# The gates of a sixteen-expert router by eight-largest and match-replace

**Trace summary.** How to read it: one execution, slowest core, us unless ns; L and a number is a source line. 1 busy time by engine, 2 the same in 40 slices (tenths; PEclk the granted TensorE clock), 3 DMA queues, 4 the chain that set the end, 5 groups by cost and what they waited for, 6 DMA issues and landing times.

```text
span 676.4 us, 7888 instructions
## 1 busy us (share of the span) xinstructions
PE 555.1 (82%) x2918; PEld 232.3 (34%) x2944; DVE 408.7 (60%) x728; ACT 291.2 (43%) x499; POOL 112.8 (17%) x101
## 2 busy tenths in 40 slices
PE   5979998867858999897996489663688797998996
PEld 2323443433324433343331223221133234444442
DVE  1587777689754322857766551689554415765775
ACT  2443411132624444444444436687334352652552
POOL 4200000103360000244354700000000000122023
PEclk9799999969968999898998599866779795997999
DMA  5298650192000000000000000000000000000000
GB/s 171 62 225 199 159 147 1 39 398 100 1 28 0 1 1 1 0 2 0 1 0 1 0 1 0 0 1 0 0 1 0 1 1 0 1 0 16 0 1 16
DMA packets 6198, 26.71 MB, mean 39 GB/s; under 512 B 1354, under 2 KB 2922, under 8 KB 4178
## 3 DMA queue, kind: packets, MB, share of 16 engines
q1 hardware_dynamic: 6162, 26.22, 13.5%
HBM read 25.53 MB, written 0.69 MB: 39 GB/s over the span
## 4 chain that ended last, share of the span: by engine, by line
PE 56%; DVE 22%; issue 10%; DMA 4%; POOL 3%; ACT 3%; SPq 1%; DVEq 0%; POOLq 0%; ACTq 0%
PE ps L573 6%; PE ps L575 6%; PE ps L574 6%; PE ps L919 4%; PE ps L929 3%; PE ps L671 3%; PE ps L920 3%; PE ps L932 3%; DVE early L1993 3%; PE ps L731 2%; DMA work<-i_rows 2%; PE ps L587 2%; POOL work L1636 2%; PE ps L841 1%; PE ps L869 1%
## 5 line engine op out<-in xcount | busy, mean ns | idle before, releaser
L1722 DVE TENSOR_TENSOR work<-work 128x512 bf16<-128x512 f32 x96 | 74.9, 789 | 43.6 <-ACT work L1578 23.8
L1578 ACT ACTIVATE work<-ps,f_sb 128x512 f32<-128x512 f32 x64 | 43.7, 686 | 41.8 <-PE ps L575 41.8
L1993 DVE TENSOR_REDUCE early<-ps 128x4 f32<-128x308 f32 x96 | 40.2, 475 | 25.3 <-PE ps L877 18.5
L1636 POOL TENSOR_TENSOR work<-work 128x512 bf16<-128x512 f32 x24 | 25.0, 1040 | 163.1 <-DVE work L2217 124.7
L573 PE MATMUL ps<-xn,arena 128*128 128x512 bf16 x124 | 50.1, 404 | 0.7 <-issue 0.2
L574 PE MATMUL ps<-xn_lo,arena 128*128 128x512 bf16 x125 | 49.6, 397 | 0.8 <-issue 0.7
L575 PE MATMUL ps<-xn,arena 128*128 128x512 bf16 x123 | 49.6, 404 | 0.2
L1684 POOL TENSOR_TENSOR work<-work 128x512 f32<-128x512 f32 x28 | 39.3, 1403 | 52.5 <-DVE work L2158 51.7
L1432 ACT ACTIVATE work<-ps 77x512 f32<-77x512 f32 x64 | 34.4, 588 | 28.7 <-PE ps L920 28.7
L671 PE MATMUL ps<-work,early 78*32 78x512 bf16 x640 | 41.6, 380 | 3.9 <-DVE work L1814 3.4
L919 PE MATMUL ps<-work,early 128*77 128x512 bf16 x96 | 40.2, 419 | 2.9 <-ACT work L1421 2.7
(11 more groups left out here) (334 smaller groups left out, 1110.0 us busy)
## 6 DMA issues: line engine op xcount, KB each, us to landing
work<-i_rows SPq DMA_DIRECT2D x20, 640.0 KB, 5.3
arena<-f3big SPq DMA_DIRECT2D x1, 4096.0 KB, 23.9
arena<-f SPq DMA_DIRECT2D x1, 3076.0 KB, 12.9
f_sb<-f SPq DMA_DIRECT2D x1, 1160.0 KB, 8.7
arena<-att SPq DMA_DIRECT2D x1, 772.5 KB, 4.3
early<-f SPq DMA_DIRECT2D x1, 514.5 KB, 14.2
x<-xT SPq DMA_DIRECT2D x2, 256.0 KB, 3.5
outT<-x SPq DMA_DIRECT2D x2, 256.0 KB, 2.0
```

The lines of the kernel that those rows point to most:

```text
L1578: A.activation(hid2[:, n % 4, :], PSQ[n % 4], ACT.Relu, bias=F3("b1")[:, n:n + 1]).then_inc(relu3.sem, 1)
L1636: P.tensor_tensor(out, src, high(src), ALU.subtract).then_inc(sem, 1)
L1722: ins = V.tensor_tensor(out, src, high(src), ALU.subtract)
L1993: V.tensor_reduce(nmx[:, b, t, HG * g:HG * g + HG], score_bank(b, u)[:, 0:HG * M].rearrange("p (h m) -> p h m", h=HG), AX.X, ALU.max, nega ...
```

**Old kernel.**

| quantity | before |
|---|---|
| median of 3 runs | 680.66 us |
| lowest and highest | 678.06, 682.77 us |
| the profiled execution's own time | 678.55 us |
| its span in the trace | 676.4 us |
| mean granted TensorE clock | 0.899 |
| PE busy | 555.1 us (82%) |
| DVE busy | 408.7 us (60%), 728 instructions |
| ACT busy | 291.2 us (43%) |
| POOL busy | 112.8 us (17%) |
| chain that ended last | PE 56%, DVE 22%, issue 10%, DMA 4% |

**Task.**

```python
probs = jax.nn.softmax(xt @ router_w.T, axis=-1)
topk_p, topk_i = jax.lax.top_k(probs, TOP_K)          # TOP_K = 4 of 16
gate = jnp.zeros_like(probs).at[jnp.arange(xt.shape[0])[:, None], topk_i].add(topk_p)
up_r = jnp.einsum('th,reh->tre', xt, routed_up)
act = jax.nn.gelu(up_r, approximate=False) * gate[:, :, None]
routed = jnp.einsum('tre,rhe->th', act, routed_down)
```

**Change tried.** For router 0 alone, the probabilities of each block of 128 tokens are written beside four sentinels of -1. An eight-largest operation per block finds the largest values in order; those past the fourth are overwritten with -1, so that they match the sentinels. A match-replace operation per block puts zero in place of the first match of each of the eight values, and the probabilities less this copy are the gates. Image 1's gates are now computed in one piece at the third slice (j == 2) of image 0's loop. The constant of just-under-one factors shrinks from 256 to 64 columns and stays in use for router 1.

```diff
@@ -221,7 +221,10 @@
         kl = piece(M, bf16)
         sel_shift = piece(H * M, bf16).rearrange("p (h m) -> p h m", h=H)
         nmx = piece(B * NT * H).rearrange("p (b t h) -> p b t h", b=B, t=NT)
-        just_under = piece(256)
+        just_under = piece(64)
+        probs = piece(NT * 20).rearrange("p (t e) -> p t e", t=NT)
+        chosen = piece(NT * 20).rearrange("p (t e) -> p t e", t=NT)
+        largest = piece(NT * 8).rearrange("p (t e) -> p t e", t=NT)
 
         base[0], at[0] = f0_sb, 0
         vf = sb("vf", [M, B, D])
@@ -2089,16 +2092,29 @@
                     dve.wait_ge(*lg_exp.after(r, b))
                     link(V.tensor_reduce(g4[:, 1, :], ex, AX.X, ALU.add))
                     link(V.reciprocal(g4[:, 2, :], g4[:, 1, :]))
+                    if r == 0:
+                        link(V.tensor_tensor(probs[:, :, 0:16], ex, tok(2), ALU.mult))
+                        for t in range(NT):
+                            last = V.max(out=largest[:, t, :], in_=probs[:, t, 0:16])
+                        link(last)
+                        link(V.memset(largest[:, :, topk:8], -1.0))
+                        for t in range(NT):
+                            last = V.match_replace(out=chosen[:, t, :], in_to_replace=largest[:, t, :],
+                                                   in_values=probs[:, t, :], imm_value=0.0)
+                        link(last)
+                        V.tensor_tensor(gates_of(r, b)[:, :, 0:16], probs[:, :, 0:16], chosen[:, :, 0:16], ALU.subtract
+                                        ).then_inc(gate_ready.sem, 1)
+                        return
                     link(V.tensor_tensor(p, ex, tok(2), ALU.mult))
                     pj = p.unsqueeze(2).broadcast_to([128, NT, ne, ne])
                     pe_ = p.unsqueeze(3).broadcast_to([128, NT, ne, ne])
-                    if r < 2:
-                        under = just_under.rearrange("p (e j) -> p e j", e=16)[:, 0:ne, 0:ne]
+                    if r == 1:
+                        under = just_under.rearrange("p (e j) -> p e j", e=8)
                         link(V.tensor_tensor(cmp2, pe_, under.unsqueeze(1).broadcast_to([128, NT, ne, ne]), ALU.mult))
                     else:
                         V.tensor_tensor(cmp1, pj, pe_, ALU.is_gt)
                         link(V.tensor_tensor(cmp2, pj, pe_, ALU.is_equal))
-                if 2 in parts and r < 2:
+                if 2 in parts and r == 1:
                     link(V.tensor_tensor(cmp1, p.unsqueeze(2).broadcast_to([128, NT, ne, ne]), cmp2, ALU.is_gt))
                 if 2 in parts and r == 2:
                     tie = C("tie").rearrange("p (e j) -> p e j", e=16)[:, 0:ne, 0:ne]
@@ -2109,9 +2125,7 @@
                     return
                 link(V.tensor_reduce(rank, cmp1, AX.X, ALU.add))
                 ga = gates_of(r, b)[:, :, 0:ne]
-                if r == 0:
-                    V.scalar_tensor_tensor(ga, rank, float(topk), p, ALU.is_lt, ALU.mult).then_inc(gate_ready.sem, 1)
-                elif r == 1:
+                if r == 1:
                     link(V.scalar_tensor_tensor(one, rank, float(topk), p, ALU.is_lt, ALU.mult))
                     link(V.tensor_reduce(g4[:, 3, :], one, AX.X, ALU.add))
                     link(V.reciprocal(g4[:, 3, :], g4[:, 3, :]))
@@ -2168,13 +2182,13 @@
             def ffn0(b):
                 if b == 0:
 
-                    link(V.tensor_scalar(just_under, C("tie"), -(2.0 ** -24), 1.0, ALU.mult, ALU.add))
+                    tie = C("tie").rearrange("p (e j) -> p e j", e=16)[:, 0:8, 0:8]
+                    V.tensor_scalar(just_under.rearrange("p (e j) -> p e j", e=8), tie, -(2.0 ** -24), 1.0, ALU.mult, ALU.add)
+                    link(V.memset(probs[:, :, 16:20], -1.0))
                     router(0, 0, 4, (0,))
                     router(0, 0, 4, (1,))
                     norm_scale(1, 1)
-                    router(0, 0, 4, (2,))
                     router(0, 1, 4, (0,))
-                    router(0, 0, 4, (3, 4))
                 gate_parts(0, b, 4)
                 for j in range(9):
                     if j == 0:
@@ -2197,8 +2211,8 @@
                         rest(h_lo[:, j % 4, :], hid2[:, j % 4, :], lo0_v.sem)
                     if j == 1:
                         kv_tables(0, b)
-                    if b == 0 and j in (2, 4, 8):
-                        router(0, 1, 4, (j // 2,))
+                    if b == 0 and j == 2:
+                        router(0, 1, 4, (1,))
 
                 dve.wait_ge(*out_done.after(1, b))
                 V.tensor_copy(y_tmp[:, :], PSQ[6]).then_inc(out_read.sem, 1)
```

**After the run.** New time over old: 0.9906, so faster.

| quantity | before | after |
|---|---|---|
| median | 679.51 us (16 runs) | 673.53 us (16 runs) |
| lowest and highest | 677.48, 689.87 us | 668.89, 681.28 us |
| ratio | 1 | 0.9906, 95% interval 0.9881 to 0.9932 |
| the profiled execution's own time, its span | 678.55, 676.4 us | 672.84, 670.3 us |
| its mean granted TensorE clock | 0.899 | 0.908 |

The kernel became 6.0 us faster, just under 1%; the forecast was 2.3 us faster. Medians and mean clocks are over all executions of a kernel, ratios and their intervals leave out its slow ones, those more than 1.5% above its fastest. Further down, "before" stands for 86 executions in three sessions (without one disturbed execution of 2,940 us), each session on another chip.

What follows compares the result with a forecast made beforehand. VectorE's in-order queue was taken to set the pace, TensorE waiting for the gates. Savings of 1.1 + 0.5 + 0.4 = 2.0 us, perhaps half a microsecond more from the constant, gave 678.4 us, range 674.8 to 682.2.

Steps and rivals of the forecast that it cites:

- The front: First image's gates, layer 0 feed-forward: second comparison and rank sum leave the path, transposes 2.2 us earlier, about 1.1 us kept.
- The new operations: Twelve small VectorE operations per image, estimated at 0.1 to 0.25 us each, 1.9 us for one image, fitting into a wait.
- The second image: Its gate work inside the first image's loop: about 0.5 us won in the middle, another 0.4 us at the loop's end.
- The smaller constant: Shrinking the constant gives perhaps half a microsecond, less than the spread of the three runs before.
- later stages should shift as a whole: Stages behind the changed feed-forward move together with its gain; no size of their own in the sum.
- a new phase of TensorE's clock: In the slower case, half speed around these rows adds to a delayed normalisation and longer loop: 684 us.

**Why the prediction was wrong.**

The prediction was 678.4 us, in a range from 674.8 to 682.2; 673.5 us were measured, below the range.

**The front, right.** The prediction said that the second comparison and the rank sum of the first image leave the path, that the transposes start 2.2 us earlier, and that a wait for a transfer takes all but 1.1 us back. They start 2.1 us earlier in the trace (140.37 for 142.46), VectorE then waits 1.46 us for a mask that lands at 148, and 0.9 us is left at the first product (0.7 to 1.9 us over eleven traces). The transfer was the mask's, not the bias vector's issued just behind it, so the size was right and the transfer was another.

**The new operations, right.** They were put at 0.1 to 0.25 us each, 1.9 us for an image. The trace has about 1.5 us: four eight-largest in 0.41 us, four match-replace of 0.08 + 0.17 us each, and a subtraction of 0.22.

**The second image, wrong by its 0.9 us.** It was to win 0.5 us in the middle of the loop and 0.4 us at its end. The lead is 0.9 us at the start of the first image's loop and 1.1 us at its end, in one pair of traces. The same loop took 14.6 and 15.7 us in two traces of the new kernel, so 0.2 us can't be told from nothing. A kernel with only the first image's gates changed takes 674.8 us, the same as the full change within what can be measured. A likely reason is that the loop waits for TensorE and GpSimd too, so that VectorE work taken out of it mostly turns into waiting; that was not tried.

**The smaller constant, wrong.** Half a microsecond was allowed for it. The pass over 64 columns takes 1.03 us, hardly less than the 1.13 us over 256. In the trace of after it ends as a GpSimd fill does:

```profile
132.87 1.16 POOL L1648 MEMSET early<- 77x1280 f32 x1
133.05 1.03 DVE L2186 TENSOR_SCALAR early<-const_sb 128x64 f32<-128x64 f32 x1
```

(134.03 and 134.08). So it looks as if the pass waits for GpSimd and its own size doesn't count; no run moved the fill. The kernel with only the first image changed kept all 256 columns and lost nothing that can be measured. The Trainium skill (SBUF — State Buffer, Who interferes with whom) lists this operation among those that can take the ports shared with GpSimd; the two ends, 0.05 us apart, fit that.

**The step that failed: later stages should shift as a whole.** The prediction took it that what the changed stage wins is passed on and nothing behind it moves by itself. It moved, in two ways, and neither had a term in the sum, which ended at 2.0 to 2.5 us.

First, at the ninth slice of the second image VectorE and GpSimd want the shared ports within 0.2 us of each other. Before the change GpSimd's 3.8 us subtraction on the next layer's weights came first, VectorE's remainder (a subtraction that makes the low part of that slice for TensorE) took 4.16 us instead of 0.7, and TensorE stood 3.48 us. After it VectorE comes 0.16 us first and the remainder takes 0.74 us. Experiments on both sides show what this is worth up to the start of the next layer. From the same instruction near 128 us (the normalisation that opens the changed feed-forward) it takes 65.0 us in the kernel before, and 61.8 and 61.7 us in the old kernel with the order turned round, by a wait of GpSimd or by 24 one-element fills at the very start. It takes 61.8 and 62.2 us in two traces of the kernel after, and 65.2 us in the kernel after with a 0.48 us fill that hands the order back to GpSimd. So the order is worth about 3.2 us there. The 24 fills only move VectorE's instructions along, so the layout of its stream is enough to flip the order, and the router's speed isn't needed.

Second, what follows did not stand still either. In the total, turning the order round in the old kernel gave 1.9 us with GpSimd's wait (677.6 us) and 1.1 us with the fills (678.4 us), less than in the trace, and each interval just reaches no gain. Handing it back in the new kernel cost 4.9 us (679.2 us against 674.3 us, the 0.48 us fill included), more than in the trace. So the total is not the sum of its stages. Part of it goes with TensorE's mean clock, 0.903 over the 28 executions of after against 0.896 over 86 of before; at 3.9 us per 0.01, found from the executions themselves, that is 2.9 of the 4.9 us between the means, and 2.0 us are left at an equal clock. What raises the clock stays open. It is not shown to be the good order together with the new router, as a kernel with both, where GpSimd also waits, had 0.899. A small delay seems to undo it: 1.35 us of idle time behind the changed layer cost 3.3 us and took the clock to 0.900, and 2.6 and 4.0 us of idle cost 4.3 and 3.9 us. For that reason the 4.9 us can't be put on the order alone. One trace of after has its last 175 us, which the change doesn't touch, 3.3 us shorter; a second trace of the same kernel has them as long as the kernel before.

**The main cause, outright.** The largest part of the gain, by the traces 3.2 us up to the next layer, comes from VectorE's remainder now starting ahead of GpSimd's long subtraction (0.7 instead of 4.2 us). That is luck of the layout: the prediction didn't have it, and the change didn't aim at it. The removed comparisons bring 0.9 us at the first product, but at the start of the next layer the traces of the new kernel (61.8 and 62.2 us) are no longer ahead of the old one with the order turned round (61.8 and 61.7 us). What stands against them is a stretch of half clock inside the second image's loop: the loop takes 22.3 us with it (granted clock 0.92) and 20.9 us at full clock in the old kernel where GpSimd waits. In three more traces, of the new kernel with idle time added behind this stretch, the loop ran at full clock in 20.7 us and the next layer would have begun after 59.3 to 59.7 us, so there the front's gain did arrive. How often it does is not known. The rest of the measured gain, 2 of the 5.2 us between the pooled medians by this count, goes with the better clock, and its cause is open.

The prediction warned of a new phase of TensorE's clock, but as a loss only; the measured gain went along with a better clock. The trace before had the sign of the first reason: one instruction of a kind that takes 0.69 us took 4.16 us, beside a GpSimd instruction that had begun 0.19 us earlier.

**What to carry to other kernels.**

Before forecasting, look through the whole trace for single instructions that take several times what others of their form take: each may be an order of two engines that a change anywhere upstream can flip, and its length is a term of the range. Such an order is better fixed by a wait than left to 0.2 us, and it has to be looked at again after every change of either engine's stream. And where a kernel's executions spread by 2% with the granted clock, compare kernels at an equal clock too, and compare the same stage in several traces of each kernel: one trace of after was 3.3 us shorter in its last stages than the next trace of the same kernel. An equal clock is no proof by itself: 1.35 us of added idle time cost 2.4 us even there.

**What the runs showed of the hardware.**

- The place of an instruction in its engine's stream can cost 0.35 us. The idle time before the same product was 0.55 and 0.56 us in the two kernels with before's layout, and 0.20 to 0.21 us in the others, the old router with 24 fills ahead among them. In the first two the trace has an instruction fetch 0.7 us after that product starts (184.4 and 185.6 us), in the others elsewhere (163 to 179 us). That the fetch causes the delay was not tried.
- On equal code the mean granted clock of single executions ran from 0.891 to 0.917 (after, 16 runs), and their times from 681 to 669 us; the slowest stood at 0.892.
- A match-replace of eight values over 20 elements is two instructions, 0.08 and 0.17 us; an eight-largest of 16 elements takes 0.16 us, four in a row 0.41 us.
